# Rows scattered per expert beside the combination, expert tiles unrolled, results scattered to the output

### What is the reference?

```python
x = x + attention(layernorm(x))                 # ends with ctx @ Wo + bo
n = layernorm(x); logits = n @ wr + br          # [4096, 8]
p = softmax(logits); top_p, top_i = top_k(p, 2)
gate = top_p[:, 0] / (top_p[:, 0] + top_p[:, 1])
for e in range(8):                              # w1[e]: [256, 1024], w2[e]: [1024, 256]
    h = gelu(n @ w1[e] + b1[e]) @ w2[e] + b2[e]
    out += where(top_i[:, 0] == e, h * gate, 0)
return x + out
```

### What was edited?

route and gather go. The rows of each expert get a region of HBM of their own (room for 4096 rows and one tile), so that a row's place can be told while combine still runs: in every second step of combine VectorE ranks the four tiles of 128 tokens that have their logits, and GpSimd scatters them with four indirect DMAs. A scattered row holds x after attention, its mean and reciprocal deviation, the gap between its two highest logits and the token's number. combine splits the weights of four experts (one half every second step); the other four are split in experts, ahead of tiles 0, 2, 4 and 5. VectorE takes the steps of the normalization one step of combine apart instead of in one. The table of owners and first rows of the tiles is made at combine's end, where SyncE also pads each region with a tile of zero rows. Weights and rows that combine wants first are loaded while attend still runs, and b1 is turned in combine.

experts is unrolled: 39 tiles, one after the other, in which the second layer of a tile comes after the first layers of two more. Each tile is loaded as one block of rows, GpSimd normalizes it, ScalarE makes the gate with a Tanh per tile, VectorE adds gate times result to x, and GpSimd scatters the rows into the output with an indirect DMA by the token's number (padding rows have a number out of range and are dropped). In the first layer the two products that share a block of high weights follow each other. The core of the diff:

```diff
-        "xs": dram("x_slots", [SLOTS, E], fp32),
-        "y": dram("y_slots", [SLOTS, E], fp32),
+        "xs": dram("x_rows", [NE * (N + P) + P, E + 4], fp32),
...
+                        load_next(sp)
...
+                def send(r):
+                    k = r % GR
+                    pool.wait_ge(slot_done, r + 1)
+                    pool.wait_ge(gap_done, r + 1)
+                    pool.wait_ge(named, r + 1)
+                    for q in range(4):
+                        pool.indirect_dma_start(out=hbm["xs"], out_offset=bass.IndirectOffsetOnAxis(ap=slot[:, k, q:q + 1], axis=0),
+                                                in_=row[:, k, q], in_offset=None, bounds_check=SPARE - 1, oob_is_err=True).then_inc(sent[k], 16)
...
+                def choose(r):
+                    dve.wait_ge(l_done, 2 * r + 2)
+                    then(dve.tensor_reduce(best[:], logits[:], AX.X, ALU.max))
+                    then(dve.tensor_tensor(equal[:], logits[:], wide(best[:]), ALU.is_equal))
+                    then(dve.tensor_tensor(equal[:], equal[:], e_less[:], ALU.mult))
+                    then(dve.tensor_reduce(top[:], equal[:], AX.X, ALU.min))
+                    then(dve.tensor_tensor(oh[:], e_less[:], wide(top[:]), ALU.is_equal))
+                    sem_wait(dve, ranked, r)
+                    dve.tensor_copy(ohb[:], oh[:]).then_inc(oh_done, 1)
...
+                def place(r):
+                    k = r % 2
+                    dve.wait_ge(ranked, r + 1)
+                    then(dve.tensor_tensor(at[:], pr[:, 0:4], each(free[:, k], 4), ALU.add))
+                    then(dve.tensor_tensor(at[:], at[:], oh[:], ALU.mult))
+                    then(dve.tensor_tensor(free[:, 1 - k], pr[:, 4], free[:, k], ALU.add))
+                    then(dve.tensor_reduce(slotf[:], at[:], AX.X, ALU.add))
+                    dve.tensor_copy(slot[:, r % GR], slotf[:]).then_inc(slot_done, 1)
...
+                def store(t):
+                    k = t % RING
+                    pool.wait_ge(ys_done, t + 1)
+
+                    pool.indirect_dma_start(out=out_h, out_offset=bass.IndirectOffsetOnAxis(ap=row[:, k, ID:ID + 1].bitcast(u32), axis=0),
...
+                def up(t, e):
+                    k = t % 2
+                    first = pe.snap(e * (2 * 2 * FI))
                     pe.wait_ge(xl_done, t + 1)
-
+                    pe.wait_ge(lo_done, halves_ready(t))
                     sem_wait(pe, g_done, IC * (t - 1))
                     for n in range(IC):
-                        terms = [(w, x, c) for w, x in (("1h", xh), ("1h", xl), ("1l", xh)) for c in range(KC)]
+                        terms = [(w, x, c) for w, xs_ in (("1h", (xh, xl)), ("1l", (xh,))) for c in range(KC) for x in xs_]
                         for m, (w, x, c) in enumerate(terms):
-                            mm = pe.matmul(ph[k][:, n], weights(w, first, c * FI + n * P, P), x[:, k, c], start=m == 0, stop=m == len(terms) - 1)
+                            mm = pe.matmul(ph[k][:, n], weights(w, first, c * FI + n * P, P), x[:, k, c],
...
+                for t in range(T + 2):
+                    if t < T:
+                        e = pe.value_load(owner[0:1, t:t + 1], min_val=0, max_val=NE - 1)
+                        first[t] = up(t, e)
+                    if t + 2 < T:
+                        turn(t + 2)
+                    if t >= 2:
+                        down(t - 2, first.pop(t - 2))
...
+                for t in range(T):
+                    if t in split_at:
+                        high_weights(split_at[t])
+                    middle(t)
+
+                    act.wait_ge(row_in[t % RING], 16 * (t // RING + 1))
+                    sem_wait(act, gate_done, t - 3)
+                    act.activation(bend[:, t % 4:t % 4 + 1], row[:, t % RING, GAP:GAP + 1], ACT.Tanh, scale=0.5).then_inc(bend_done, 1)
+                    if t + 2 < T:
+                        high(t + 2)
...
+                def finish(t):
+                    k = t % RING
+                    e = dve.value_load(owner[0:1, t:t + 1], min_val=0, max_val=NE - 1)
+                    dve.wait_ge(bend_done, t + 1)
+                    sem_wait(dve, ys_done, t - 1)
+                    dve.tensor_scalar(gate[:, t % 2:t % 2 + 1], bend[:, t % 4:t % 4 + 1], 1.0, 0.5, ALU.add, ALU.mult).then_inc(gate_done, 1)
+                    dve.wait_ge(gate_done, t + 1)
+                    dve.wait_ge(y_done, t + 1)
+                    if t == 0:
+                        dve.wait_ge(b_in, 16)
+                    if t >= 2:
+                        dve.wait_ge(stored[(t - 2) % RING], 16 * ((t - 2) // RING + 1))
+                    dve.scalar_tensor_tensor(out=ys[:, t % 2], in0=py[t % 2][:], scalar=1.0 / WS, in1=b2[:, ds(e, 1)].rearrange("p a n -> p (a n)"),
+                                             op0=ALU.mult, op1=ALU.add).then_inc(hout_done, 1)
+                    dve.wait_ge(hout_done, t + 1)
+                    dve.scalar_tensor_tensor(out=ys[:, t % 2], in0=ys[:, t % 2], scalar=gate[:, t % 2:t % 2 + 1], in1=row[:, k, 0:E],
```

More of the change, by code:

```diff
@@ L828, with load_first, combine @@
 WS = 64.0
-def combine(nc, io, hbm, w1, w2, logits):
+KC, IC = E // P, FI // P
+MEAN, RSTD, GAP, ID = E, E + 1, E + 2, E + 3
+ROW = E + 4
+ROOM = N + P
+SPARE = NE * ROOM
+EARLY = 4
+XR, GR = 4, 3
+def load_first(sp, io, first, first_in, x, x_in):
+    wo, bo, wr, br, b1r = first
+    sp.dma_start(wo[:], io["L0_attn_Wo"].rearrange("(c p) n -> p c n", p=P)).then_inc(first_in, 16)
+    sp.dma_start(bo[:], io["L0_attn_bo"].rearrange("(a n) -> a n", a=1).to_broadcast([P, E])).then_inc(first_in, 16)
+    sp.dma_start(wr[:], io["L0_ffn_wr"].rearrange("(c p) n -> p c n", p=P)).then_inc(first_in, 16)
+    sp.dma_start(br[:], io["L0_ffn_br"].rearrange("(a n) -> a n", a=1).to_broadcast([P, NE])).then_inc(first_in, 16)
+    sp.dma_start(b1r[:], io["L0_ffn_b1"].rearrange("e (c p) -> (e c) p", p=P)).then_inc(first_in, 16)
+    x_h = io["L0_attn_q"].rearrange("b (t p) e -> p t b e", p=P)
+    for i in range(XR):
+        sp.dma_start(x[:, i], x_h[:, i]).then_inc(x_in[i], 16)
+def combine(nc, io, hbm, w1, w2, raw, raw_in, hi_done, lo_done, b1, owner, first_row, first, first_in, x, x_in):
     with ExitStack() as ctx:
@@ L837, in combine @@
         ident = sb("c_ident", [P, P])
[L838 to L844, removed]
-        xnt = sb("c_xnt", [P, 2, B, 2, P])
+        wo, bo, wr, br, b1r = first
+        ones, below = sb("c_ones", [P, P], bf16), sb("c_below", [P, P], bf16)
+        e_less, starts_at, ione = sb("c_e_less", [P, 4, NE]), sb("c_starts", [P, SLOT_TILES, NE]), sb("c_ione", [P, NE])
+        numbers = sb("c_numbers", [P, ST, B], i32)
+        ct, xn = sb("c_ct", [P, 2, B, 2, P]), sb("c_xn", [P, 2, B, E])
+        row = sb("c_row", [P, GR, 4, ROW])
+        stats = sb("c_stats", [P, B, 6])
+        xnt = sb("c_xnt", [P, 2, B, 2, P])
+        logits = sb("c_logits", [P, 4, NE])
+        best, second, top = (sb(f"c_{n}", [P, 4]) for n in ("best", "second", "top"))
+        eps, warm, sd = sb("c_eps", [P, 1]), sb("c_warm", [P, 1]), sb("c_sd", [P, 2, B])
+        equal, masked, oh = (sb(f"c_{n}", [P, 4, NE]) for n in ("equal", "masked", "oh"))
+        ohb = sb("c_ohb", [P, 4, NE], bf16)
+        free = sb("c_free", [P, 2, NE])
+        at, slotf, slot = sb("c_at", [P, 4, NE]), sb("c_slotf", [P, 4]), sb("c_slot", [P, GR, 4], u32)
+        begin, cnt, rem, room, end = (sb(f"c_{n}", [P, NE]) for n in ("begin", "cnt", "rem", "room", "end"))
+        cnti, remi, tail = (sb(f"c_{n}", [P, NE], i32) for n in ("cnti", "remi", "tail"))
+        past = sb("c_past", [P, SLOT_TILES, NE])
+        ownf, own7, skip, rowf = (sb(f"c_{n}", [P, SLOT_TILES]) for n in ("ownf", "own7", "skip", "rowf"))
+        fill = sb("c_fill", [P, ROW])
         ps = lambda n, s: ctx.enter_context(nc.psum_tensor(n, s, fp32))
@@ L849, in combine @@
         pl = [ps(f"c_pl{k}", [P, B, NE]) for k in range(2)]
[L850 to L854, removed]
+        pr, pb1 = ps("c_pr", [P, 5, NE]), ps("c_pb1", [P, NE * IC])
+        ident_done, consts, below_done, fill_done, numbers_done, free_set = (
+            sem(f"c_{n}") for n in ("ident_done", "consts", "below_done", "fill_done", "numbers_done", "free_set"))
+        b1_turned, b1_done = sem("c_b1_turned"), sem("c_b1_done")
+        ct_in = [sem(f"c_ct_in{k}") for k in range(2)]
+        sent = [sem(f"c_sent{k}") for k in range(GR)]
+        eps_done, xb_done, o_done, x1_done, stats_done, mv_done, sd_done, rs_done, xn_done, turned, xnt_done, lp_done, l_done = (
+            sem(f"c_{n}") for n in ("eps", "xb", "o", "x1", "stats", "mv", "sd", "rs", "xn", "turned", "xnt", "lp", "l"))
+        step, oh_done, ranked, gap_done, named, slot_done, tail_done, filled, tables = (
+            sem(f"c_{n}") for n in ("step", "oh", "ranked", "gap", "named", "slot", "tail", "filled", "tables"))
         x_h = io["L0_attn_q"].rearrange("b (t p) e -> p t b e", p=P)
```

(170 more changed lines are left out.)

412 lines of the change are left out of this document (134 added, 278 removed).

### What does the profiler show before the change?

One profiled execution on the slowest core, in us unless ns is written; L12 is line 12 of the kernel. 1 busy time (PEld: TensorE's weight loads), 2 busy tenths in 40 slices (PEclk: granted clock), 3 DMA queues, 4 the chain that ended last, 5 costly groups with the idle time before them and its releaser, 6 DMA issues. The chain is left out here.

```text
span 2234.5 us, 42825 instructions
## 1 busy us (share of the span) xinstructions
PE 1930.8 (86%) x14195; PEld 841.2 (38%) x14196; DVE 1589.8 (71%) x2795; ACT 1481.1 (66%) x3059; POOL 1235.5 (55%) x1586
## 2 busy tenths in 40 slices
PE   6868999999999999999999999999955623999990
PEld 3521333333333333333333333333324423777770
DVE  3468899999999999999999999999106631333332
ACT  2212898999899989998999899989833311333330
POOL 3256677777777777777777777777202333000005
PEclk9965999999999999999999999999976656999995
DMA  4476676677667766777677667775427842111107
GB/s 111 150 213 222 159 197 190 186 199 189 196 187 195 196 193 187 193 197 194 187 190 194 198 186 189 198 196 174 125 81 232 255 159 81 34 32 38 38 26 228
DMA packets 341854, 368.41 MB, mean 165 GB/s; under 512 B 35168, under 2 KB 314160, under 8 KB 340912
## 3 DMA queue, kind: packets, MB, share of 16 engines
q1 hardware_dynamic: 326112, 331.56, 53.2%
q0 software_dynamic: 5072, 17.88, 2.5%
q10 hardware_dynamic: 10496, 16.78, 2.4%
HBM read 203.82 MB, written 153.92 MB: 160 GB/s over the span
## 5 line engine op out<-in xcount | busy, mean ns | idle before, releaser
L776 DVE TENSOR_REDUCE a_top<-a_m 128x1 f32<-128x512 f32 x2048 | 1272.7, 681 | 114.7 <-PE a_m L637 103.7
L761 ACT ACTIVATE a_p<-a_sc 128x512 f32<-128x512 f32 x2048 | 1109.8, 605 | 135.1 <-PE a_sc L658 54.7
L637 PE MATMUL a_m<-a_mk,a_mq 48*128 48x512 f16 x2048 | 724.9, 394 | 18.6 <-DVE a_top L776 18.5
L676 PE MATMUL a_o<-a_p,a_v 128*32 128x512 f32 x4096 | 546.5, 606 | 0.7 <-ACT a_p L761 0.7
L658 PE MATMUL a_sc<-a_ql,a_kk 51*128 51x512 f16 (+3 forms) x1280 | 414.1, 350 | 0.8 <-ACT a_p L761 0.5
L564 POOL TENSOR_SCALAR a_over<-a_diff 128x512 f32<-128x512 f32 (+2 forms) x384 | 365.0, 950 | 33.6
L658 PE MATMUL a_sc<-a_qr,a_kk 51*128 51x512 f16 (+3 forms) x1152 | 337.5, 346 | 0.2
L747 ACT ACTIVATE a_stage<-a_r 128x384 f32<-128x384 f32 x512 | 251.5, 491 | 81.0 <-PE a_r L630 64.7
L666 PE MATMUL a_sc<-a_ident,a_band 128*128 128x128 f32 x1472 | 273.7, 293 | 0.0
L637 PEld LDWEIGHTS a_m<-a_mk,a_mq 48*128 48x128 f16 x2048 | 191.6, 94 | 143.9 <-DVE a_top L776 87.3
L658 PEld LDWEIGHTS a_sc<-a_ql,a_kk 51*128 51x128 f16 x1280 | 116.9, 93 | 296.2 <-ACT a_p L761 232.7
(11 more groups left out here) (163 smaller groups left out, 1997.6 us busy)
## 6 DMA issues: line engine op xcount, KB each, us to landing
band_rows<-a_stage SPq DMA_DIRECT2D x128, 764.0 KB, 4.7
a_band<-band_rows SPq DMA_DIRECT2D x128, 512.0 KB, 4.6
a_band<-band_rows SPq DMA_DIRECT2D x128, 256.0 KB, 5.6
c_raw<-in_L_ffn_w ACTq DMA_DIRECT2D x16, 1024.0 KB, 9.2
a_mq<-q_stack SPq DMA_DIRECT2D x64, 192.0 KB, 5.3
a_kk<-k_stack SPq DMA_DIRECT2D x64, 192.0 KB, 3.9
a_v<-v_all SPq DMA_DIRECT2D x32, 256.0 KB, 4.5
a_mk<-k_stack SPq DMA_DIRECT2D x64, 96.0 KB, 5.4
```

What stands on the lines that cost most here:

```text
L637: pe.matmul(ring[(4 * T + x) % 3][:], mq[at, k, t * P:(t + 1) * P], mk[at, k, c0:c0 + 4 * P], start=True, stop=True).then_inc(to_take, 1)
L676: mm = pe.matmul(o[VC * g:VC * g + VC, :], v[:, k, j], pb[:, s % 2, 4 * P * g:4 * P * (g + 1)], start=j == 0, stop=True, skip_group_check= ...
L761: act.activation(pb[:, s % 2, 4 * P * bank:4 * P * (bank + 1)], sc[u % 3][:], ACT.Exp, scale=SOFT).then_inc(exps, 1)
L776: dve.tensor_reduce(top[:, k, t, quarter_:quarter_ + 1], ring[(4 * T + x) % 3][:], AX.X, ALU.max).then_inc(taken, 1)
```

### How long did it take before?

| what | us |
|---|---|
| device time, median of three | 2235.93 |
| device time of the profiled execution | 2236.37 |
| span of its profile | 2234.5 |
| TensorE / VectorE / ScalarE / GpSimd busy | 1930.8 / 1589.8 / 1481.1 / 1235.5 |
| gather, from the first step on the chain of waits (2180.69) to the end of the span | 53.8 |

### Faster or slower?

Run time went down by 5.3%.

The changed kernel takes 2117.2 us, the median of four executions (2112.7 to 2123.9), against 2236.99 us before (2235.86 to 2238.24): a ratio of 0.9467, 95% interval 0.944 to 0.9494. The profiled executions have spans of 2234.5 and 2113.5 us.

| stretch | before | after | difference |
|---|---|---|---|
| start, to the issue of attend's last store of the context | 1653.9 | 1647.6 | -6.3 |
| to combine's first add of projection and x | 20.2 | 8.8 | -11.4 |
| to its last (16th) add | 122.0 | 144.9 | +22.9 |
| to the experts' first turn | 79.9 | 31.4 | -48.5 |
| to the end of VectorE's last result | 302.0 | 275.5 | -26.5 |

The account below looks back on a forecast made before the run. Combine was taken as bound by VectorE's chain, experts by TensorE, with scatters and gathers idling the large engines between and behind; 2235.9 - 45 - 47 - 20 - 7.5 - 4 + 8 = 2120 us, range 2092 to 2148.

Parts of the forecast that it names:

- the step on combine: In combine: VectorE's chain falls from 7.6 to about 6.3 us a step, some 20 us less.
- The scatters hide: Between combine and experts: scatters run beside combine; some 28 us take the place of 73 us, so 45 us saved.
- its 73 us: Before the change, from combine's last normalized row at 1802.63 to the experts' first turn at 1875.98, mostly 32 indirect DMAs.
- The last block goes: Behind the last tile: 54 us of gather give way to one finish and one scatter, some 7 us; 47 us saved.
- The two terms that it priced: In combine: half of the 2.5 us splits leave; some 14 small operations of 0.2 us per two steps come.
- The waits that it meant: In combine: waits for weights, which the staggered order was to remove; no separate size given.
- 39 tiles instead of 40: In experts, bound by TensorE at 7.5 us a tile: one tile fewer, 7.5 us less.
- 0.1 us a tile from the unrolling: In experts: unrolling the loop may take 0.1 us off each tile, 4 us less in all.
- 8 us of stalls: At the start of experts: the four experts split inside cost some 8 us of stalls.
- The order of the products: In experts: the new order removes no products, and nothing was expected of it.
- Two table loads per tile: In experts, if Gelu and Tanh share no table: two 1.3 us loads per tile, beside the path while ScalarE stays under 7.5 us.
- the strongest way to the other side: In experts: table loads and scatter waits in series make a tile 10.6 us, 120 us more, ending at 2240 us.

### Why was the prediction right, and where a step of it missed?

2120 us were predicted and 2117.2 measured, within 3 us. The main cause is as predicted: before, GpSimd started 64 indirect DMAs one after another, 32 scatters 1.28 us apart ahead of the experts and 32 fetches 1.32 us apart behind them (medians), while the large engines waited. The fetches are gone, with the block load, adds and stores around them, and the scatters run beside other work. The nearness of the total is partly luck, as the step on combine missed by 25 us and others made up for it. The main cause shows twice. Between the traces the stretch from combine's last add to the experts' first turn went from 79.9 to 31.4 us and the one behind the last result from 56.5 to 5.3, together 99.7 of the 121.0 us by which the profile's span fell. And with 62 of the 64 DMAs left out of the kernel before, all blocks, loads, adds and stores kept, it took 2171.3 instead of 2235.8 us: 64.5 us were those DMAs, and 35.1 us of the last block remained.

Point by point:

- The scatters hide, 45 us saved: 48.5 measured from the last add of projection and x, and 47.9 from the last normalized row, from which the prediction counted its 73 us. What comes in their place (last scatters, ranks, tables, first load and normalization) was sized at 28 us from that row and took 25.5. It is made up otherwise than foreseen: not the last four scatters but the last twelve stand behind the last add, 17.2 us beside the ranks and tables, and the block then waits for the padding of the eight regions, which landed at 1828.0, 3.6 us behind the last scatter, and which the sum did not have.
- The last block goes, 47 us saved: 51.2 measured, since 5.3 us stand behind the last result.
- Combine gets 20 us shorter, as half of the weight splits leave and the staggered order removes waits: **this step failed**. From its first to its last add it took 144.9 us instead of 122.0, 22.9 us more: 9.7 us a step, where 6.3 were forecast, and 8.1 before, where the prediction took 7.6. The two terms that it priced cancel, eight splits of 2.5 us less (20 us) against eight times fourteen small operations of 0.2 us more (22 us), so its 20 us stood on the waits alone. The waits that it meant did go: before, VectorE waited 44.3 us for ScalarE's part of the weights, afterwards not at all. But 80.4 us of waits came ahead of the add, where there had been one of 18.0 ahead of the first; VectorE's busy time fell from 76.9 to 67.0 us and its idle time rose from 45.2 to 77.9. What was not drawn was the new order's dependence. VectorE now adds the tiles of step i ahead of normalizing those of step i-1, and TensorE's queue holds the turn of step i-1 in front of the projection of step i+1. Add, normalize, turn, logits, projection, add became one circle of 8.9 us; before, the same circle had two steps to go round. With nothing changed but that VectorE normalizes the step before ahead of the add, the 15 steps took 106.8 us and the kernel 2083.2 us. TensorE's clock can explain only a part: its granted share from the first add to the last was 0.65 before and 0.60 after, and a turn, the logits and a projection together took 5.7 and 6.2 us a step (means), at most some 8 of the 22.9 us (an estimate). The second thing that the sum left out was the ring of three row buffers: the add of a group needs the buffer whose four scatters have just been started, 37.8 us of waiting; with a fourth buffer alone the steps took 123.3 us and the kernel 2100.0 us. That the steps vary from one execution to the next doesn't explain it: in three profiles with the old combine they took 114.8 to 122.0 us, in three with the new one unaltered 143.6 to 144.9.
- This was made up for by gains that the sum did not have. Combine began 11.4 us sooner after attention (8.8 instead of 20.2 us), because its weights and first rows were loaded during attention; before, its first projection waited until 1670.3 for a bias that had been queued last, at 1662.1. Attention's last store came 6.3 us sooner; over the profiles of this study it was issued at 1653.9 to 1658.2 us with the old start (three) and at 1647.6 to 1651.5 with the new one (five). Five DMAs that filled the slots with zeros stood ahead of the identity that TensorE waited for, 2.7 us on GpSimd; the rest of this difference is not explained.
- Experts: 39 tiles instead of 40 and 0.1 us a tile from the unrolling, less 8 us of stalls, 3.5 us in all: mis-sized, 26.5 us measured. A tile went from 7.50 to 6.96 us. With the loop unrolled in the kernel before and nothing else, a tile took 7.33 us, the experts 7.0 us less and the kernel 10.3, so unrolling is worth 0.17 us a tile, a little more than the 0.1 forecast. The other 0.37 us a tile, some 14 us in all, came with the new order of the tiles (the second layer two tiles back, one expert's number read at a time), a term that the sum did not have: TensorE lost its gap ahead of each pair (1.04 us before) and its wait for VectorE. One tile and 39 times 0.54 us make 28.6 us, so some 2 us are left for the stalls, not 8 (an estimate from these numbers).
- The order of the products is worth nothing: the trace agrees, 3.90 us for a tile's first layer with either order. That is 81 ns a product of 128 columns. The Trainium skill, "TensorE: Matmul & The Clock Gate", section "Back-to-back issue gap", gives about 81 ns for each product of 128 columns in a stream of pairs of weight load and product; the trace, with a granted clock of 1.00, agrees. Every product has its own weight load in the trace (14231 of each after the change), so two neighbours with the same weights save none. By the times alone a difference of up to some us can't be excluded: the changed kernel with the old order took 2122.8 us, with overlapping intervals.
- Two table loads per tile, should Gelu and Tanh not share a table, did not come: ScalarE loads one table, 1.28 us, ahead of the tiles and none between them. Nor did the strongest way to the other side, table loads and waits for the scatters in series in each tile: a tile took 6.96 us, not 10.6.

In sum, the predicted 20 us from combine were 5.2 us in the other direction (22.9 - 11.4 - 6.3, with attention's share), 25 us off; the experts were 23 us better than foreseen and the two DMA stretches 8 us. The total was near because these errors cancelled, and that is luck, not the sum's merit.

### What carries over to other kernels?

Where one engine starts small indirect DMAs in a row and the others wait, their number times the pitch (here 1.3 us) is an estimate of what can be won, as long as nothing else waits behind them: leaving out 31 scatters gave 42.5 us here, where 31 times the pitch is 40, but leaving out 31 fetches gave 21.4 of 41, because a block load then ended last. When the order within a software pipeline changes, follow one item from the engine that now runs first round to that same engine and add up the durations, with each queue's own order in it; the sum by busy time said 6.3 us a step, the circle took 8.9. A ring of buffers that a transfer must empty needs a place for the group in flight beside those being filled: a fourth buffer instead of three was worth 17 us here.

### What did the runs show of the hardware?

- In the changed kernel the first indirect DMA of a group of four took 2.24 to 2.27 us on GpSimd in six of the eight groups, and the others 0.97 to 1.00. In the last two groups, which followed the group before by 1.2 and 0.3 us, the first took 0.97 as well.
- GpSimd's normalization of 128x256 took a median of 1.77 us with eight row buffers and 1.22 us with ten, for the same instruction. What makes it longer is not shown; what differs is when it runs beside the other engines, and the place of the buffers.
- With ten row buffers instead of eight in experts 141 us of GpSimd's waiting went and the kernel's time did not change measurably (2119.0 against 2117.2 us); the spread over four executions was 2.1 instead of 11.2 us.
